# Attention kernel: projection of batch 0 moved from the qkv phase to the first slots of batch 1's attention

## What was changed

The projection of batch 0 leaves batch 1's qkv phase. Its 32 units (four groups of eight pairs of heads, two matmul calls each) are issued between the row scores of batch 1's attention, three per slot, from slot 0 on. They accumulate in PSUM banks of the column scores and of the sums, which are not in use until slot 8 or 11. ScalarE copies the sums of a group out at slots 3, 6, 8 and 11, into buffers of the exponentials; GpSimd multiplies by the gate and adds to x; VectorE takes the statistics at the end of the phase. The first column score waits for all eight copies, and ScalarE's exponentials of slots 12 and 13 wait for the additions that read the same buffers.

```diff
+            def product(self, pe, n):
+                i, p = n // (H // 2), n % (H // 2)
+                if n == 0:
+                    pe.wait_ge(proj_loaded.sem, proj_loaded.at(16 * 34))
+                if i > 1 and p == 0:
+                    pe.wait_ge(proj_copied.sem, proj_copied.at(2 if i == 2 else 5))
+                for qh in range(2):
+                    r = 64 * qh
+                    mm = pe.matmul(self.ps[i][qh][:, 0:C], self.mem.oT[r:r + 64, p, i * P:i * P + P],
+                                   self.mem.wp[r:r + 64, p, :], start=p == 0, stop=p == H // 2 - 1)
+                if p == H // 2 - 1:
+                    mm.then_inc(mm_done.sem, 2)
+
+            def copy(self, act, i):
+                act.wait_ge(mm_done.sem, mm_done.at(2 * i + 2))
+                for qh in range(2):
+                    act.activation(self.y(2 * i + qh), self.ps[i][qh][:, 0:C], ACT.Copy).then_inc(proj_copied.sem, 1)
+
+            def tile(self, n):
+                return TB * self.b + TB // 2 * (n % 2) + n // 2
+
+            def add(self, pool, n):
+                pool.wait_ge(proj_copied.sem, proj_copied.at(n + 1))
+                pool.tensor_tensor(self.y(n), self.y(n), gate_b[:, self.l, 0, self.b, :], ALU.mult).then_inc(gated.sem, 1)
+                pool.wait_ge(gated.sem, gated.at(n + 1))
+                pool.tensor_tensor(x[:, self.tile(n), :], x[:, self.tile(n), :], self.y(n), ALU.add).then_inc(added.sem, 1)
+
+            def stats(self, dve, n):
+                dve.wait_ge(added.sem, added.at(n + 1))
+                dve.bn_stats(stats[:, self.tile(n), :], x[:, self.tile(n), :])
...
@@ qkv_phase @@
-                        elif b > 0:
-                            pe.wait_ge(gated.sem, gated.at(TB - 2 + 2 * t))
...
                         if b > 0:
                             mem.spread_last(pe, tp_ps[0][:, :])
-                            for i in range(TB // 2):
-                                proj.project(pe, i)
...
-                        if b > 0:
-                            for i in range(TB // 2):
-                                proj.residual(dve, i)
...
@@ attention_phase @@
+                if b > 0:
+                    proj = Projection(l, b - 1, mem, lambda n: pr[:, 1 + n // 4, n % 4, 0:C],
+                                      [(col_ps[1], col_ps[2]), (o_ps, col_ps[0]), (col_ps[1], col_ps[2]), (o_ps, col_ps[1])])
+                    UNITS = TB // 2 * PAIRS
+                    COPY_AT = {3: 0, 6: 1, 8: 2, 11: 3}
+
+                def project(pe, s, half):
+                    n = 2 * s + half
+                    for u in range(3 * n // 2, min(UNITS, 3 * (n + 1) // 2)):
+                        proj.product(pe, u)
...
+                    if b > 0 and c == 0 and e == 0:
+                        pe.wait_ge(proj_copied.sem, proj_copied.at(TB))
...
                             if s < ROWS:
                                 rows(pe, s, 0, 0)
+                            if b > 0:
+                                project(pe, s, 0)
...
                             if s < ROWS:
                                 rows(pe, s, 1, 1)
+                            if b > 0:
+                                project(pe, s, 1)
...
+                            if b > 0 and s in COPY_AT:
+                                proj.copy(act, COPY_AT[s])
+                            if b > 0 and 1 <= c <= 2:
+                                act.wait_ge(added.sem, added.at(4 * c))
...
                         for p in range(PAIRS - 3, PAIRS - 1):
                             invert(dve, p)
+                            if b > 0:
+                                for n in range(4 * (p - PAIRS + 3), 4 * (p - PAIRS + 3) + 4):
+                                    proj.stats(dve, n)
...
+                        if b > 0:
+                            for n in range(4):
+                                proj.add(pool, n)
                         for p in range(PAIRS):
                             max_parts(p)
+                            if b > 0 and p == 0:
+                                for n in range(4, TB):
+                                    proj.add(pool, n)
```

More of the change, by code:

```diff
@@ L163, in build @@
         row_taken = signal("row_taken")
+        proj_copied = signal("proj_copied")
         u_step = signal("u_step")
@@ L927, in project, with moved @@
                 mm.then_inc(mm_done.sem, 2)
+            def product(self, pe, n):
[24 more added lines that the diff above has]
+                dve.bn_stats(stats[:, self.tile(n), :], x[:, self.tile(n), :])
+            def moved(self):
+                for s in (mm_done, gated, added, proj_copied):
+                    s.passed(TB)
             def residual(self, dve, i):
@@ L960, in qkv_phase @@
                 tp_ps = [bank(f"tp{l}{b}{k}", ctx) for k in range(2)]
-                if b > 0:
-                    proj = Projection(l, b - 1, mem, mem.w2r[:, H // 2:H // 2 + 2, :],
-                                      [ps[:, qh, :] for ps in qkv_ps for qh in range(2)])
                 is3 = l == 2
@@ L1195, in _ @@
                                     split(dve, t + 2, t % 2)
-                if b > 0:
-                    proj.passed()
                 if b == 0:
@@ L1414, in _ @@
                         spread(PAIRS - 2)
+                if b > 0:
+                    proj.moved()
                 rowscores.passed(2 * ROWS)
```

## The program it belongs to

```python
h = _modulate(_layernorm(x), shift_msa, scale_msa)
x = x + gate_msa * _attention(h, W_qkv, b_qkv, W_proj, b_proj)
# _attention:
scores = jnp.einsum('blhd,bmhd->bhlm', q * scale, k)
attn = jax.nn.softmax(scores, axis=-1)
o = jnp.einsum('bhlm,bmhd->blhd', attn, v).reshape(b, l, c)
return o @ W_proj + b_proj
h = _modulate(_layernorm(x), shift_mlp, scale_mlp)
```

## Baseline

| what | us |
|---|---|
| time, median of 3 | 2989.82 (2989.19 to 2990.05) |
| the profiled execution's own time | 2988.46 |
| its span in the trace | 2986.7 |
| TensorE (PE) busy | 2585.2 (87%) |
| VectorE (DVE) busy | 2004.6 (67%) |
| ScalarE (ACT) busy | 1299.7 (44%) |
| GpSimd (POOL) busy | 304.8 (10%) |
| mean granted TensorE clock | 0.893 |

### One profiled run, no edit

How to read it: one execution, slowest core, us unless ns; L and a number is a source line. 1 busy time by engine, 2 the same in 40 slices (tenths; PEclk the granted TensorE clock), 3 DMA queues, 4 the chain that set the end, 5 groups by cost and what they waited for, 6 DMA issues and landing times. The chain is left out here.

```text
span 2986.7 us, 50862 instructions
## 1 busy us (share of the span) xinstructions
PE 2585.2 (87%) x18996; PEld 1734.0 (58%) x18996; DVE 2004.6 (67%) x3845; ACT 1299.7 (44%) x2646; POOL 304.8 (10%) x740
## 2 busy tenths in 40 slices
PE   6889779988986988998898498989896898799788
PEld 3468553364335956336433398989895334533388
DVE  1567669847957556985895655454657894799564
ACT  1000138845872123884587221111114585478521
POOL 0555400010000000001000000000001000100000
PEclk9678789997997988999798699999998799889889
DMA  4200000000010000000001011010000000000100
GB/s 146 52 1 1 4 6 9 14 8 1 14 38 18 0 23 4 9 17 5 1 14 38 18 40 40 0 40 0 1 11 16 2 17 13 1 6 17 48 1 32
DMA packets 46449, 54.40 MB, mean 18 GB/s; under 512 B 22057, under 2 KB 36539, under 8 KB 45968
## 3 DMA queue, kind: packets, MB, share of 16 engines
q1 hardware_dynamic: 46258, 51.83, 6.2%
HBM read 47.93 MB, written 2.70 MB: 17 GB/s over the span
## 5 line engine op out<-in xcount | busy, mean ns | idle before, releaser
L1351 DVE TENSOR_REDUCE mx<-row_ps 128x2 f32<-128x1024 f32 x768 | 918.3, 1220 | 77.1 <-PE row_ps L1254 72.6
L1332 ACT ACTIVATE pr<-cps 128x512 f32<-128x512 f32 x1536 | 824.8, 600 | 159.4 <-PE cps L1273 136.9
L1254 PE MATMUL row_ps<-ks,qs 54*128 54x512 f32 x1536 | 469.7, 495 | 51.7 <-DVE mx L1351 46.1
L1273 PE MATMUL cps<-qs,ks 56*128 56x512 f32 x1536 | 504.1, 487 | 6.4 <-ACT pr L1332 2.9
L1287 PE MATMUL o_ps<-pr,val 128*32 128x256 f32 (+1 forms) x5760 | 481.3, 409 | 0.0
L1273 PEld LDWEIGHTS cps<-qs,ks 56*128 56x128 f32 x1536 | 211.3, 190 | 336.6 <-ACT pr L1332 269.8
L1558 ACT ACTIVATE oT<-up 128x512 f32<-128x512 f32 (+1 forms) x240 | 133.1, 555 | 557.7 <-PE up L849 550.8
L847 PE MATMUL up<-hh,w1h 128*128 (+1 forms) x864 | 250.6, 290 | 66.4 <-DVE w L773 66.4
L1254 PEld LDWEIGHTS row_ps<-ks,qs 54*128 54x128 f32 x1536 | 192.5, 206 | 127.1 <-DVE mx L1351 118.7
L1287 PEld LDWEIGHTS o_ps<-pr,val 128*32 128x32 f32 x5760 | 116.1, 108 | 243.2 <-issue 152.0
L1581 PE MATMUL dn<-w2h,gh 128*128 128x288 f32 x864 | 255.4, 296 | 0.0
(11 more groups left out here) (263 smaller groups left out, 3596.6 us busy)
## 6 DMA issues: line engine op xcount, KB each, us to landing
inv_b<-inv_d SPq DMA_DIRECT2D x168, 64.0 KB, 2.0
w2r<-in_fc_w SPq DMA_DIRECT2D x6, 1296.0 KB
w1r<-in_fc_w SPq DMA_DIRECT2D x12, 576.0 KB
wa<-in_ada_w SPq DMA_DIRECT2D x6, 864.0 KB
wv<-in_rot_W SPq DMA_DIRECT2D x3, 1536.0 KB
sums<-o_sb SPq DMA_DIRECT2D x168, 2.0 KB, 1.8
wqr<-in_qkv_w SPq DMA_DIRECT2D x6, 432.0 KB
w1r<-in_fc_w SPq DMA_DIRECT2D x18, 144.0 KB
```

The source lines that it names most:

```text
L1254: mm = pe.matmul(row_ps[half][:, h, :], qs[r:r + KD, p, t * P:t * P + P], ks[r:r + KD, p, half * 512:half * 512 + 512], start=True, stop=True)
L1273: pe.matmul(col_ps[n % 3][:, :], ks[r:r + KA, p, kt * P:kt * P + P], qs[r:r + KA, p, qh * 512:qh * 512 + 512], start=True, stop=True).then ...
L1332: act.activation(pr[:, c % 3, e, :], col_ps[n % 3][:, :], ACT.Exp).then_inc(col_free.sem, 1)
L1351: dve.tensor_reduce(mx[:, p % 2, :, t, half], row_ps[half][:, :, :], AX_X, ALU.max).then_inc(rowmax.sem, 1)
```

## A guess before measuring

The projection ahead of batch 1's first qkv product was taken as all on the path: per layer -16.7 + 2 + 2 + 1 - 2 = -13.7 us, three times -41 us, giving 2949 us, range 2939 to 2970.

## Measured

The edit saved 1.1% of the run time.

| | before | after |
|---|---|---|
| time, median of 4 runs each | 2989.94 us (2989.19 to 2994.39) | 2958.58 us (2948.95 to 2965.09) |
| ratio | | 0.9889, interval 0.9856 to 0.9923 |
| profiled execution, span in the trace | 2986.7 us | 2951.6 us |
| mean granted TensorE clock | 0.893 | 0.903 |

The changed kernel is faster by 31 us of the median; 41 were forecast.

A forecast was written before the change was run, and what follows sets the result against it.

The forecast's parts named there:

- a fuller start of the attention phase: Head of batch 1's attention: TensorE needs 1.22 us per half slot against 1.14, giving back 2 us over 21 half slots.
- the queue ahead of the qkv products: Batch 1's qkv phase: the first qkv product waits behind batch 0's projection; removing it saves 16.7 us per layer.
- the warm-up: Start of batch 1's qkv phase: first qkv products run at the low clock the projection bore, giving back about 2 us.
- The step that failed: Batch 1's attention: TensorE kept full from the first slot should keep its clock of 1.00, winning 2 us per layer.
- The wait for the copies: Batch 1's attention: the column scores wait once for the last copies, 1 us per layer, a guess.
- The term itself: Batch 1's attention: 2 us per layer won by a TensorE that keeps the clock of 1.00.
- The other side: Head of batch 1's attention: clock falls, half slot takes 2.2 us instead of 1.14, layer loses 9 us: 3018 us.

## Review

### Why the forecast had the right direction and was 6 to 10 us too large

The forecast of 2949 us was a sum per layer: -16.7 us for the projection's queueing ahead of the first qkv product, +2 for a cold clock there, +2 for a fuller start of the attention phase, +1 for a wait, and -2 for a TensorE kept at full clock. Measured were 2958.58 us against 2989.94, and 2957.10 against 2992.35 when the same kernel was run again. The attention phase below is counted in slots, of two half slots each; slots 0 to 10 are its head, where a half slot held only two row scores for TensorE and the taking of their maxima for VectorE, and where the projection now runs.

**The main cause of the gain is the queue ahead of the qkv products, and it was sized rightly.** Before, the first qkv product of batch 1 began at 643.2 us, behind 17.7 us of projection, with its operands ready by 626.5 us. After, it began at 626.46 us. The qkv phases became shorter by 15.3, 13.7 and 14.4 us, 43.4 us in all; 14.7 per layer, 44.1 in all, were forecast with the warm-up included. With the projection left out altogether the kernel took 2946.01 us in place of 2992.35, 46 us less, and its qkv phases were shorter by 13.7, 13.7 and 14.5 us. So the room came from taking the work away there, whatever took it in.

**The warm-up was a real term.** In the trace after, the first qkv matmuls of the first layer follow each other by 0.36 us, at a clock of 0.50, until 630.1 us, and by 0.20 us behind that: ten at 0.16 us more are 1.6 us, where the forecast had 2. In the second layer the half clock lasted for 5.8 us of the qkv matmuls in place of 3.4, and that phase is the one that was shortened by only 13.7 us. The Trainium skill says in "TensorE: Matmul & The Clock Gate", section "What's actually happening", that the throttled state is the default and that activity releases it. The trace agrees: the clock stood at 0.50 in the nearly idle 620 to 625 us and rose only when the qkv matmuls had run for some time.

**The head cost nothing, where 2 us were forecast.** VectorE kept 1.14 us per half slot (15 maxima in 17.05 us), with six projection matmul instructions, on average, between the row scores. The forecast had taken 0.139 us for each from a stretch that was partly at half clock; at full clock, two that work on different rows of the array ran 0.24 us apart, 0.12 each. Two row scores and six of those are 0.39 + 0.72 = 1.11 us, just below VectorE's pace.

**The step that failed is the last one, that a TensorE full from the first slot "should keep the clock of 1.00 with which it came".** It kept it through the head, and lost it right behind. The projection ends in slot 10, the weighted sums begin in slot 13, and in the slots between TensorE was busy 3.38 of 4 us; most of the idle part was the end of a wait of 0.91 us for the copies. Then the granted clock stood at 0.50 from 705.0 to 715.3 us. There column scores, row scores and weighted sums all run, TensorE was busy 3.97, 4.00 and 4.00 of 4 us, and VectorE had to wait for it, for 2.07, 0.93, 0.94 and 0.36 us. The stretch from the first row score to the first copy of attention's sums became longer by 2.6, 1.8 and 3.6 us in the three layers, 8.0 us in all, where +1 was forecast for each. These 5 us too many are most of the 6 us by which the traces (35.1 us less) miss the 41.

Four variants, with and without the fall of the clock and with and without the hosted projection's copies, show what each costs in that stretch. An unread matmul is one that is issued only to occupy TensorE. "Transition" is the five half slots between the projection's end and the weighted sums.

| layers 0 / 1 / 2 | at 0.50 behind the head, us | stretch, us |
|---|---|---|
| kernel before, head and transition filled with unread matmuls | 0 / 0 / 0 | 50.0 / 49.9 / 50.0 |
| kernel before, head alone filled | 6.8 / 6.8 / 10.2 | 52.1 / 52.0 / 54.0 |
| changed kernel, transition filled, one call per half slot | 0 / 0 / 0 | 50.5 / 50.6 / 50.6 |
| changed kernel | 10.2 / 10.2 / 10.2 | 54.6 / 53.8 / 54.7 |

- The fall of the clock is the loss: with one unread matmul call in each half slot of the transition, the clock stayed at 1.00, the changed kernel's stretch was shorter by 3.2 to 4.1 us, 11.4 us in all, and the kernel took 2935.21 us (ratio 0.982, against 0.9882 for the changed kernel) though it did more work. The wait for the copies was still there. A little over half of the difference in time lies in these stretches; the rest is not explained by the edit.
- With two calls in each, the clock stayed at 1.00 as well, but each half slot became some 0.2 us longer than VectorE's pace: 52.3 us and 2947.45 us, 9.7 us below the changed kernel on the same chip.
- The fall does not need the copies: in the kernel before with the head alone filled it came all the same, with the same gap of 2.07 us in VectorE's work in the first layer; in the third, where it lasted 10.2 us, the gaps were 2.07, 0.93, 0.94 and 0.38 us and the stretch 54.0 us, as in the changed kernel but for the copies' 0.6 us. Its time of 2990.78 us was that of the kernel before, which spends most of the head at 0.50 instead (stretch 52.0, 52.0 and 51.1 us).

**The term itself was sized rightly, for a kernel that meets its condition.** From the kernel before to the first row of the table the stretch fell by 2 us in the first two layers and by 1.1 in the third. In the changed kernel the sign was turned, since the low clock left the head, where VectorE sets the pace, and came where VectorE waits for TensorE.

**The wait for the copies** was put at 1 us as a guess. TensorE waited 0.91 us, VectorE 0.46 us for it, and the first and third rows of the table differ by 0.6 us per layer.

**The other side**, a head at half clock and 3018 us, did not happen: every window of the head shows 1.00.

The sum as it was: -43.4 us in the qkv phases, +8.0 in the stretches above, +1.5 in the rest of the attention, -1.2 elsewhere, -35.1 us between the traces. Of the +1.5 us, 1.4 lie in the second layer's attention, where the clock stood at 0.64 in 1588 to 1592 us; with nothing hosted a like stretch of 139.3 us stood in the third layer instead, so it does not come from the hosting. The -1.2 us hide larger parts: the stretch between the attention phases of the first two layers took 292.2 us in place of 288.8, the next such one 690.1 in place of 693.5. Single executions of the changed kernel lay up to 16 us apart; the four of the first measurement were 2953, 2964, 2965 and 2949 us at mean granted clocks of 0.903, 0.897, 0.896 and 0.903. The longer ones had the lower clock; why is left open. The stretches that the argument rests on repeat to 0.2 us in a second trace of the changed kernel.

### What to carry to other kernels

When work is moved into the holes of an engine, look at the slots behind the last piece of it as well: a short stretch of thin work there can cost the clock just when the next stage needs all of it. Here the fall of the clock cost 11 of the 43 us that the move had gained, and five more matmul calls per layer, in the right slots, kept it away. The Trainium skill, "TensorE: Matmul & The Clock Gate", section "HAM oscillation — how this bites in real kernels", tells of loops in which the engine falls back to the low clock at every turn and advises ordering the work so that it stays warm. This kernel agrees in that it fell back once per layer; the loops there lost the clock in waits for transfers, whereas here TensorE's longest wait ahead of the fall was 0.91 us, and 0.40 us where the head alone was filled.

Price a matmul that is to fill holes from a stretch at the clock that it will run at, not from one with a warm-up in it; and see that the filling per slot stays below the pace of the engine that sets it. Twice the filling gave back about half of what the light one had won (ratios to the kernel before: 0.9882 unfilled, 0.982 light, 0.9849 heavy).

### What the runs showed of the hardware

- The granted clock fell though TensorE, in the slots ahead of the fall, was never idle for more than 0.91 us at a time: after 3.38 us busy of 4 in the changed kernel, and after 3.53 of 4 where the head alone was filled and TensorE waited for nothing longer than 0.40 us. In the qkv phase, on the other hand, 4.13 us busy of 5 went on at 1.00. Why the one stretch loses the clock and the other keeps it is not shown here.
- The busy time does not tell the two apart. In the same 4 us counted from the first row score, the changed kernel (first line), whose clock then fell, was busy 3.37 us with 15 matmuls; with the light filling (second line), where it stayed at 1.00, 3.40 us with 21:

```profile
699.99:703.99 4.00, 3.37 (x15) 1.84 (x16) 3.54 (x4) 3.35 (x9) 3.15 (x4) 1.00 0.00 0
702.20:706.20 4.00, 3.40 (x21) 2.62 (x23) 3.54 (x4) 3.23 (x8) 3.15 (x4) 1.00 0.00 0
```

- Projection matmuls on 64 rows each, issued in turn for the upper and the lower half of the array, started in pairs, one pair every 0.24 us at full clock.
